# POOL's token steps without a loop, and a gather indexed by a column of the id table

## The chip, the cores and the metric

One NeuronCore of a Trainium2 chip. The metric is the device time of one execution in microseconds (us), the median of several runs. The engines are named as in the profile: PE (matrix products), DVE (vector operations), ACT (activations and scaled copies), POOL (powers here, and the DMAs with a list of row numbers) and SP (which here only issues DMAs). Each engine has its own instruction stream and waits on semaphores for the others.

## The reference

Two parts run one after the other on 2048 tokens of 256 numbers (two batches of 1024). The first is a set of conditioned layer norms, put together and sent through a small network:

```
h = _ln(x, pw_g[pathway_ids], pw_b[pathway_ids])      # a gain and a bias row per token, 250 rows to choose from
h = _ln(h, cp_g[compartment_ids], cp_b[compartment_ids])
t = _ln(x, tm_g[time_steps], tm_b[time_steps])
m, n, r = x + one small network's output each, of memory, noise and resource state
s = _ln(x, ms_g[scale_type], ms_b[scale_type])
cat = concatenate([w[0]*h, w[1]*t, w[2]*m, w[3]*n, w[4]*r, w[5]*s])
y = _ln(silu(cat @ W1 + b1) @ W2 + b2, int_g, int_be)
```

The second is a mixture of 8 experts: the logits y @ w_gate choose two experts for each token, each expert computes silu(y @ w1) * (y @ w3) @ w2 with 896 hidden numbers, and the two results are weighted and added to x.

## The kernel before

Tokens are taken in 16 tiles of 128, one token to a partition. The kernel has three stages. A short prologue loads tables and computes the conditions. The token stage takes each tile through norms, the small network, routing and a scatter of its rows into per-expert regions in HBM (routed_rows). The expert stage then reads these regions in tiles of 128 rows and adds each result into the output.

The token stage is a pipeline by hand. Each engine runs a function step(n) for n = 0 to 19, and in it does its work for several tiles at different distances from n. A helper, pipeline, writes the first 6 and the last 6 steps out and runs the 8 between them as a loop of two steps per turn; semaphore values and column numbers inside it come from registers. Every engine's token stage goes through this helper.

In step n the engines do the following, in this order.

- POOL: gather_pw for tile n+2 (the row numbers are copied from column n+2 of pw_ids to a one-wide tile pw_idx, L551, and after a wait for that copy an indirect DMA fetches each token's gain and bias row, 2 KB, into pw, L554); root_a for tile n+1 (r_a, one over a standard deviation, a power, L559); scatter for tile n-4 (two indirect DMAs, L585, once DVE has the slots, L1073); root_y for tile n-2 (r_y, L559) and exp_gap for tile n-3 (q_, L559).
- DVE: affine_a for tile n+1 (multiply and add with the gathered rows, L949 and L952, then statistics, of which st_a, L962, is the last and what root_a waits for), interleaved with slots for tile n-4; gain for tile n (L991, L992); bias_a (L966, behind r_a); row numbers (L1017); statistics of y for tile n-2 (L999 to L1006) interleaved with the routing of tile n-3 (from L1029, behind PE's logits, to L1048); bias_y (nm_y, L1012, behind r_y); and in every second step one weight subtraction, rest_of_unit (L1080), of which more below.
- ACT: copies out of PSUM, the normalisations, silu, and in every second step one cast of a weight unit (L758). Its norm_y (L705) waits for nm_y.
- PE: the transposes of tile n, the row tables' products, the ranks of tile n-4, the transposes of s1 and of y (L1342, behind norm_y), the first network for tile n-1 (L1319 to L1324), the second for tile n-2 (L1353, L1355) and the logits of tile n-3 (L1363).
- SP: the load of the transposed tokens (L439), a piece of the expert weights of about a megabyte (L460), and the copy of x to the output (L468). It waits for PE's first network of two tiles before.

The expert weights are held as a rounded half (fp16, by ACT) and the rest (bf16, by DVE, L1080, two inputs in SBUF), and this splitting runs beside the token stage, a unit of 896 columns every second step.

pw has two buffers, so that the gather of tile n+2 waits until affine_a of tile n is done. The DMAs of POOL run in a queue of their own beside SP's, on the same 16 DMA engines.

Of the kernel before, what the change touches and what calls it, by code (L numbers as in the profile page):

```python
# [13 lines left out]
I32 = mybir.dt.int32  # L14
U32 = mybir.dt.uint32

P = 128
B, S, D = 2, 1024, 256
T = B * S
NTOK = T // P  # L20
# [72 lines left out]
def pipeline(engine, body, first, last, head, tail):  # L93


    lo, hi = first + head, last - tail
    for n in range(first, lo):
        body(Tile(n // 2, n % 2))
    with engine.Fori(lo // 2, lo // 2 + (hi - lo) // 2) as pair:
        body(Tile(pair, 0).plus(lo % 2))  # L100
        body(Tile(pair, 0).plus(lo % 2 + 1))
    for n in range(hi, last):
        body(Tile(n // 2, n % 2))
# [23 lines left out]
def adaln_moe(nc, a, out, routed):  # L127
    with ExitStack() as ctx:
        def sb(name, shape, dt=F32):
            return ctx.enter_context(nc.sbuf_tensor(name, shape, dt))  # L130

        def sem(name):
            return ctx.enter_context(nc.semaphore(name))
# [11 lines left out]
        ln_gb = sb("ln_gb", [P, 2, DC])  # L145
        wgate = sb("wgate", [P, DC, E])
        pw_ids = sb("pw_ids", [P, NTOK], I32)
        pw_idx = [sb(f"pw_idx{p}", [P, 1], I32) for p in range(2)]
        minus_half = sb("minus_half", [P, NTOK])
        gates = sb("gates", [KR, 4 * D], BF16)  # L150
        shifts = sb("shifts", [KR, D], BF16)
# [158 lines left out]
        s_pw = [sem(f"s_pw{p}") for p in range(2)]  # L310
# [48 lines left out]
        meta_step = sem("meta_step")  # L359
        yo_done = sem("yo_done")  # L360
        s_add = sem("s_add")
        idx_done = sem("idx_done")
        s_pwid = sem("s_pwid")

        relay_s, relay_p, relay_v = sem("relay_s"), sem("relay_p"), sem("relay_v")
# [175 lines left out]
        def _(pool):  # L541
# [5 lines left out]
            def gather_pw(t):  # L547
                if not t.is_first(2):
                    pool.wait_ge(a_step, t.at(AN_, -AN_))
                    pool.sem_inc(relay_p, 1)  # L550
                nc.gpsimd.tensor_copy(pw_idx[t.parity][:], pw_ids[:, bass.ds(t.at(), 1)]).then_inc(idx_done, 1)  # L551
                pool.wait_ge(idx_done, t.at(1, 1))
                pool.sem_inc(relay_p, 1)
                nc.gpsimd.indirect_dma_start(  # L554
                    pw[:, t.parity, :], None, a["pw_tab"],
                    bass.IndirectOffsetOnAxis(ap=pw_idx[t.parity][:, 0:1], axis=0)).then_inc(s_pw[t.parity], 16)

            def power(o, base, exponent, s):
                nc.gpsimd.tensor_tensor(o, base, exponent, ALU.pow).then_inc(s, 1)  # L559

            pool.wait_ge(s_pwid, 16)
            gather_pw(Tile(0, 0))
            gather_pw(Tile(0, 1))
            pool.wait_ge(pro_p, 3)

# [32 lines left out]
            def add_w_x():  # L598
                pool.wait_ge(pro_a, SCALED)
                pool.wait_ge(pro_v, REST2)  # L600
                nc.gpsimd.tensor_tensor(w_x, w_in[:, 4:6, :], w_in[:, 6:8, :], ALU.add).then_inc(pro_p, 1)
                pool.wait_ge(pro_p, WX - 1)
                nc.gpsimd.tensor_tensor(w_x, w_x, w_in[:, 8:10, :], ALU.add).then_inc(pro_p, 1)

            def step(n):
                works = (2, gather_pw), (1, root_a), (-4, scatter), (-2, root_y), (-3, exp_gap)
                if isinstance(n.pair, int) and n.at() == NTOK + 1:
                    works = (-2, root_y), (-4, scatter), (-3, exp_gap)
                for lag, work in works:
                    if n.plus(lag).inside(NTOK):  # L610
                        work(n.plus(lag))
                    if n.is_first() and work == gather_pw:
                        add_w_x()
                for k, (first, last) in enumerate(GROUPS):
                    if isinstance(n.pair, int) and n.at() == k + 1:
                        pool.wait_ge(pro_v, VARXS[k])
                        power(rstd_x[:, first:last], var_x[:, first:last], minus_half[:, first:last], pro_p)

            pipeline(pool, step, 0, NTOK + 4, HEAD, TAIL)

            def add_tile(t):

# [877 lines left out]
HEAD, TAIL = 6, 6  # L1500
# [88 lines left out]
```

## Time and profile before

| | us |
|---|---|
| median of 3 runs | 460.72 (460.51 to 461.07) |
| the profiled execution | 458.31 |
| its span, first to last instruction | 456.5 |
| busy PE | 389.5 (85%) |
| busy DVE | 275.8 (60%) |
| busy ACT | 240.3 (53%) |
| busy POOL | 173.7 (38%), 176 instructions |

The token stage ends at about 157 us and the expert stage takes the rest. The mean granted clock of PE is 0.946; it is full in the looped token steps and falls between the two stages. Busy shares are means over the three stages. Times inside the trace count from the start of the span, and every timeline row has the start of an instruction, its duration, the engine and line, and in brackets the idle time of the engine just ahead of it with what ended it.

### The profile page before, as it was taken

What the parts mean: (1) busy time and instruction counts of PE and PEld (TensorE: products, weight loads), DVE (VectorE), ACT (ScalarE), POOL (GpSimd) and SP (SyncE); (2) the same over time, 40 slices, a digit from 0 to 9 for tenths busy, and PEclk for the clock granted to TensorE, in tenths of its full rate; (3) what the DMA queues carried; (4) which work ended last, traced back from release to release, by engine and by line L of the source; (5) the groups of instructions that cost most, each with busy time, mean ns of one, the idle gap of its engine ahead of it and who ended that gap; (6) DMA issues with size and microseconds to landing.
All of it is one profiled execution on the core that took longest, in us unless ns stands there. A gap on an engine that the chain in (4) does not pass through costs nothing.

```text
span 456.5 us, 10711 instructions
## 1 busy us (share of the span) xinstructions
PE 389.5 (85%) x2496; PEld 270.6 (59%) x2532; DVE 275.8 (60%) x898; ACT 240.3 (53%) x494; POOL 173.7 (38%) x176
## 2 busy tenths in 40 slices
PE   5789989999995157879779999999999999999962
PEld 3367768778874024546446666666666666666541
DVE  2888888778865788878764454544545445443420
ACT  3737666776666087777744453453544535444420
POOL 3535678777555402545532212122121221212121
PEclk9679999999999568999999999999999999999986
DMA  7976677888879642345446656465565655657581
GB/s 256 340 261 185 240 231 262 269 243 274 254 228 332 219 163 54 64 83 96 75 75 115 101 90 117 89 111 105 85 119 93 103 113 84 118 96 96 89 104 14
DMA packets 93971, 69.03 MB, mean 151 GB/s; under 512 B 71032, under 2 KB 88457, under 8 KB 93563
## 3 DMA queue, kind: packets, MB, share of 16 engines
q1 hardware_dynamic: 85338, 55.07, 47.3%
q0 software_dynamic: 8032, 13.15, 15.0%
q10 hardware_dynamic: 576, 0.53, 0.4%
q8 instruction: 10, 0.16, 0.2%
q14 instruction: 15, 0.11, 0.1%
HBM read 39.86 MB, written 12.36 MB: 114 GB/s over the span
## 4 chain that ended last, share of the span: by engine, by line
PE 49%; issue 14%; POOL 11%; DVE 9%; DMA 8%; ACT 5%; SPq 1%; POOLq 1%; DVEq 0%; ACTq 0%
PE bank L1404 15%; PE bank L1402 15%; PE bank L1403 13%; DMA both<-both 5%; POOL routed_rows L585 4%; POOL both L554 2%; POOL q_ L559 2%; PE bank L1411 2%; DVE both L1167 2%; DMA both<-routed_rows 1%; POOL r_y L559 1%; DVE both L1180 1%; POOL pw_idx L551 1%; ACT both L794 1%; PE bank L1282 1%
## 5 line engine op out<-in xcount | busy, mean ns | idle before, releaser
L1402 PE MATMUL bank<-w_all,both 128*128 x576 | 175.1, 310 | 17.4 <-DVE both L1167 7.6
L1404 PE MATMUL bank<-w_all,both 128*128 x576 | 174.7, 310 | 2.0 <-issue 0.2
L1403 PE MATMUL bank<-w_all,both 128*128 x541 | 163.2, 305 | 0.0
L627 POOL DMA_INDIRECT out_rows<-both,tok x36 | 57.7, 1603 | 186.6 <-DVE both L1196 174.3
L1402 PEld LDWEIGHTS bank<-w_all,both 128*128 128x128 f16 x576 | 56.8, 99 | 50.2 <-issue 25.6
L785 ACT CAST both<-both 128x512 f16<-128x512 f32 x72 | 40.7, 565 | 81.0 <-DVE both L1175 64.7
L1180 DVE TENSOR_TENSOR both<-both 128x512 bf16<-128x512 f32 x72 | 50.6, 703 | 48.9 <-ACT both L785 48.9
L1175 DVE TENSOR_TENSOR both<-both,bank 128x512 f32<-128x512 f32 x72 | 44.2, 614 | 56.0 <-PE bank L1404 55.0
L1404 PEld LDWEIGHTS bank<-w_all,both 128*128 128x128 bf16 x576 | 57.0, 99 | 26.9 <-issue 1.3
L1403 PEld LDWEIGHTS bank<-w_all,both 128*128 128x128 f16 x576 | 56.8, 99 | 26.5 <-issue 1.1
L778 ACT ACTIVATE both<-bank 128x512 f32<-128x512 f32 x72 | 38.9, 540 | 45.7 <-PE bank L1404 45.5
L758 ACT CAST w_all<-w_all 128x896 f16<-128x896 f32 (+1 forms) x48 | 45.0, 939 | 13.5 <-DVE w_all L1080 11.9
L1324 PE MATMUL bank<-w_all,both 128*128 128x256 f32 x192 | 47.5, 385 | 0.0
L1080 DVE TENSOR_TENSOR w_all<-w_all 128x896 bf16<-128x896 f32 (+1 forms) x38 | 42.0, 1115 | 1.8 <-ACT w_all L758 0.8
L1324 PEld LDWEIGHTS bank<-w_all,both 128*128 128x128 f32 x192 | 35.4, 190 | 4.2
L585 POOL DMA_INDIRECT routed_rows<-both,slot x28 | 28.8, 1029 | 11.7 <-issue 7.9
L635 POOL TENSOR_TENSOR w_all<-w_all 128x896 bf16<-128x896 f32 x10 | 21.3, 2128 | 29.1 <-ACT w_all L758 29.1
L794 ACT ACTIVATE both<-bank,ln_gb 128x128 f32<-128x128 f32 x74 | 29.6, 450 | 0.4 <-PE bank L1411 0.4
L1167 DVE TENSOR_TENSOR both<-both 128x256 bf16<-128x256 f32 x37 | 18.8, 509 | 16.8 <-ACT both L801 16.7
L1411 PE MATMUL bank<-ident,both 128*128 128x128 f32 x74 | 14.6, 280 | 12.6 <-DMA both<-routed_rows 12.6
L554 POOL DMA_INDIRECT both<-in_pw_tab,pw_idx x16 | 17.8, 1113 | 13.7 <-POOL pw_idx L551 13.7
L1411 PEld LDWEIGHTS bank<-ident,both 128*128 128x128 f32 x74 | 10.2, 144 | 21.0 <-DMA both<-routed_rows 10.4
(152 smaller groups left out, 495.3 us busy)
## 6 DMA issues: line engine op xcount, KB each, us to landing
w_all<-in_w_exp SPq DMA_DIRECT2D x16, 1008.0 KB
both<-routed_rows SPq DMA_DIRECT2D x38, 129.0 KB, 2.1
w_all<-in_w_exp SPq DMA_DIRECT2D x2, 2048.0 KB, 9.2
both<-in_x_t SPq DMA_DIRECT2D x16, 128.0 KB
out_rows<-w_all SPq DMA_DIRECT2D x16, 128.0 KB
w_all<-in_x SPq DMA_DIRECT2D x2, 768.0 KB, 11.5
w_all<-in_w_exp SPq DMA_DIRECT2D x1, 1280.0 KB, 7.2
both<-both SPq DMA_TRANSPOSE x72, 3.2
```

The costliest lines, as they stand in the source:

```text
L585: nc.gpsimd.indirect_dma_start(routed, bass.IndirectOffsetOnAxis(ap=slot_of(i)[:, k:k + 1], axis=0), rows_of(i)[:, k, :], None).then_inc(s ...
L627: nc.gpsimd.indirect_dma_start(out, bass.IndirectOffsetOnAxis(ap=tok[t.parity][:, 0:1], axis=0), yo[:, t.parity, :], None, compute_op=ALU. ...
L758: nc.scalar.copy(w_hi[:, bass.ds(u.at(2 * I), I)], w_all[:, bass.ds(u.at(I, SHIFT * I), I)]).then_inc(split_hi, 1)
L778: nc.scalar.activation(sg[h], bank[2 * h][:, 0:n], ACT.Silu).then_inc(sg_done[h], 1)
L785: nc.scalar.copy(hsp[h].bitcast(F16)[:, 0:n], hh[h]).then_inc(hi_done[h], 1)
L1080: nc.vector.tensor_tensor(w_lo[:, bass.ds(u.at(2 * I, I), I)], w_all[:, bass.ds(u.at(I, SHIFT * I), I)], w_hi[:, bass.ds(u.at(2 * I), I)], ...
L1175: nc.vector.tensor_tensor(hh[h], sg[h], bank[2 * h + 1][:, 0:width[h]], ALU.mult).then_inc(h_done[h], 1)
L1180: nc.vector.tensor_tensor(hsp[h].bitcast(BF16)[:, n:2 * n], hh[h], hsp[h].bitcast(F16)[:, 0:n], ALU.subtract).then_inc(lo_done[h], 1)
L1324: last = mm(o, cat[:, p, n, :], w_in[:, c, :], start=False, stop=(n == 5))
L1402: mm(o, x_hi, w(w_hi, 0), start=first, stop=False)
L1403: mm(o, x_hi, w(w_lo, 1), start=False, stop=False)
L1404: return mm(o, x_lo, w(w_hi, 0), start=False, stop=last)
```

## The change

Two things in POOL's program. The token steps are written out, all 20, in place of six, a loop of eight, and six. With the step number known when the program is built, the gather takes its row numbers from column n+2 of pw_ids itself. The copy into pw_idx, the semaphore of that copy, the wait for it and one increment of a relay semaphore are gone, and so are the two small tiles. The other engines' programs are as before, with their loops.

```diff
@@ gather_pw
                 if not t.is_first(2):
                     pool.wait_ge(a_step, t.at(AN_, -AN_))
                     pool.sem_inc(relay_p, 1)
-                nc.gpsimd.tensor_copy(pw_idx[t.parity][:], pw_ids[:, bass.ds(t.at(), 1)]).then_inc(idx_done, 1)
-                pool.wait_ge(idx_done, t.at(1, 1))
-                pool.sem_inc(relay_p, 1)
                 nc.gpsimd.indirect_dma_start(
                     pw[:, t.parity, :], None, a["pw_tab"],
-                    bass.IndirectOffsetOnAxis(ap=pw_idx[t.parity][:, 0:1], axis=0)).then_inc(s_pw[t.parity], 16)
+                    bass.IndirectOffsetOnAxis(ap=pw_ids[:, t.at():t.at() + 1], axis=0)).then_inc(s_pw[t.parity], 16)
@@ behind POOL's step(n)
-            pipeline(pool, step, 0, NTOK + 4, HEAD, TAIL)
+            for n in range(NTOK + 4):
+                step(Tile(n // 2, n % 2))
```

Also gone are the declarations of pw_idx and idx_done.

## Rows read from the trace of the kernel before

**Rows 1.** The chain of work that ended last, share of the span by engine (page).
```profile
PE 49%; issue 14%; POOL 11%; DVE 9%; DMA 8%; ACT 5%; SPq 1%; POOLq 1%; DVEq 0%; ACTq 0%
```

**Rows 2.** Looped steps: length; busy PE, PEld, DVE, ACT, POOL; PE clock, DMA share, GB/s.
```profile
65.40:121.00 55.60, 51.93 (x328) 43.83 (x329) 44.92 (x245) 38.02 (x93) 42.40 (x57) 1.00 0.81 262
```

**Rows 3.** Page, costliest groups: the gather (busy, mean ns; idle before, releaser).
```profile
L554 POOL DMA_INDIRECT both<-in_pw_tab,pw_idx x16 | 17.8, 1113 | 13.7 <-POOL pw_idx L551 13.7
```

**Rows 4.** Timeline of POOL in a long cycle (start us, duration us, [idle before, releaser]).
```profile
92.58 0.54 POOL L559 TENSOR_TENSOR q_<-euler,gap 128x1 f32<-128x1 f32 x1
93.10 0.96 POOL L551 COPY pw_idx<-pw_ids 128x1 int32 x1
94.93 1.05 POOL L554 DMA_INDIRECT both<-in_pw_tab,pw_idx  x1 [0.87 <-POOL pw_idx L551]
96.06 0.57 POOL L559 TENSOR_TENSOR r_a<-st_a,minus_half 128x1 f32<-128x1 f32 x1
97.02 1.02 POOL L585 DMA_INDIRECT routed_rows<-both,slot  x1 [0.39 <-issue]
```

**Rows 5.** Timeline of DVE in the same long cycle.
```profile
92.62 0.21 DVE L1012 TENSOR_SCALAR nm_y<-st_y,r_y 128x1 f32<-128x1 f32 x1
92.92 1.09 DVE L1080 TENSOR_TENSOR w_all<-w_all  x1
...
95.75 0.20 DVE L962 TENSOR_SCALAR st_a<-st_a 128x1 f32<-128x1 f32 x1
...
99.95 0.21 DVE L1012 TENSOR_SCALAR nm_y<-st_y,r_y 128x1 f32<-128x1 f32 x1 [0.85 <-POOL r_y L559]
```

**Rows 6.** Timeline of DVE in a short cycle, the one ahead of that.
```profile
86.21 0.21 DVE L1012 TENSOR_SCALAR nm_y<-st_y,r_y 128x1 f32<-128x1 f32 x1 [0.97 <-POOL r_y L559]
...
88.33 0.15 DVE L962 TENSOR_SCALAR st_a<-st_a 128x1 f32<-128x1 f32 x1
...
90.91 0.17 DVE L1029 MAX8 top<-bank 128x8 f32<-128x8 f32 x1 [0.50 <-PE bank L1363]
...
92.34 0.16 DVE L1048 TENSOR_TENSOR seen<-seen,oh_sum 128x8 bf16<-128x8 bf16 x1
```

**Rows 7.** Timeline of POOL in the same short cycle.
```profile
86.13 0.55 POOL L559 TENSOR_TENSOR q_<-euler,gap 128x1 f32<-128x1 f32 x1
...
87.83 1.05 POOL L554 DMA_INDIRECT both<-in_pw_tab,pw_idx  x1 [0.87 <-POOL pw_idx L551]
```

**Rows 8.** Timeline of POOL in a step already without a loop.
```profile
124.03 0.55 POOL L559 TENSOR_TENSOR r_a<-st_a,minus_half 128x1 f32<-128x1 f32 x1 [2.86 <-DVE st_a L962]
124.88 1.03 POOL L585 DMA_INDIRECT routed_rows<-both,slot  x1 [0.30 <-issue]
```

**Rows 9.** Timeline of DVE: where the first multiply stood behind the gather.
```profile
80.24 0.42 DVE L949 TENSOR_TENSOR both<-both 128x256 f32<-128x256 f32 x1 [0.26 <-DMA both<-in_pw_tab,pw_idx]
...
101.06 0.42 DVE L949 TENSOR_TENSOR both<-both 128x256 f32<-128x256 f32 x1 [0.89 <-DMA both<-in_pw_tab,pw_idx]
...
101.53 0.41 DVE L952 TENSOR_TENSOR both<-both 128x256 f32<-128x256 f32 x1
...
106.93 0.21 DVE L1012 TENSOR_SCALAR nm_y<-st_y,r_y 128x1 f32<-128x1 f32 x1 [0.68 <-POOL r_y L559]
```

**Rows 10.** Timeline of POOL: the gather that ran meanwhile.
```profile
101.44 1.05 POOL L554 DMA_INDIRECT both<-in_pw_tab,pw_idx  x1 [0.87 <-POOL pw_idx L551]
```

**Rows 11.** Timeline, all engines: a scatter issued inside a weight subtraction.
```profile
145.02 1.08 DVE L1080 TENSOR_TENSOR w_all<-w_all 128x896 bf16<-128x896 f32 x1
...
145.17 1.84 POOL L585 DMA_INDIRECT routed_rows<-both,slot  x1 [0.31 <-issue]
```

**Rows 12.** Timeline, all engines: the first matmul of the expert stage.
```profile
163.02 0.69 PE L1411 MATMUL bank<-ident,both 128*128 128x128 f32 x2 [10.34 <-DMA both<-routed_rows]
```

**Rows 13.** The gather by its line: from issue to landing.
```profile
DMA to landing us min/median/max: 3.4/5.3/8.2
```

**Rows 14.** Page, DMA queues: packets, MB, share of 16 engines.
```profile
q14 instruction: 15, 0.11, 0.1%
```

More of the change, by code:

```diff
@@ L147, in adaln_moe @@
         pw_ids = sb("pw_ids", [P, NTOK], I32)
-        pw_idx = [sb(f"pw_idx{p}", [P, 1], I32) for p in range(2)]
         minus_half = sb("minus_half", [P, NTOK])
@@ L361, in adaln_moe @@
         s_add = sem("s_add")
-        idx_done = sem("idx_done")
         s_pwid = sem("s_pwid")
```

## The prediction

> **What bounds the kernel now.** I read the chain of waits first: PE holds 49% of it, POOL 11%, DVE 9% [rows 1]. PE's share is the expert stage, which nothing here touches; POOL's lies in the token stage. So the second view is the stretch of the eight looped steps: 55.60 us, PE busy 51.93, DVE 44.92, POOL 42.40, the DMA engines 0.81 of the time [rows 2]. POOL is busy for only 76% and yet on the chain. The page's groups say why: ahead of its 16 gathers it stood 13.7 us behind the index copy [rows 3].
>
> Third, the timelines of POOL and DVE side by side. I count a cycle from one bias of y on DVE (nm_y, L1012) to the next. There are two kinds. In a long cycle DVE first does a weight subtraction (L1080), in a short one it does not. Nine cycles have POOL on the chain with a gather in them, the eight of the loop and the last ahead of it: five long, four short.
>
> In the long cycle [rows 4, 5] nm_y starts at 92.62, L1080 runs from 92.92 to 94.01, then the affine chain of the next tile ends with st_a at 95.75 + 0.20 = 95.95. POOL meanwhile does q_, the copy, the gather, which ends at 94.93 + 1.05 = 95.98. Its power r_a starts at 96.06, the first scatter at 97.02, and after two scatters and r_y DVE can start the next nm_y at 99.95, for which it stood 0.85 idle. The cycle lasts 7.33 us. The reader is to see that two strands arrive at r_a within 0.03 us of each other: POOL's (copy and gather) and DVE's (subtraction and affine chain). Shortening the first alone uncovers the second.
>
> In the short cycle [rows 6, 7] nm_y starts at 86.21 and the next at 92.62, 6.41 us on. St_a is there at 88.33 + 0.15 = 88.48; the gather ends at 87.83 + 1.05 = 88.88. POOL is late by 0.40 here. But DVE's routing has stood 0.50 for the logits of PE (L1029), it ends with L1048 at 92.50, and the nm_y of 92.62 shows no idle time at all [rows 5], where those of 86.21 and 99.95 waited on POOL. DVE and POOL reach the end of a short cycle together too.
>
> **The change part by part.** The copy goes, and with it the wait for its own result and one relay increment. The gather can start when POOL is ready for it. For a DMA behind a power operation the trace has that in a step that is already without a loop: r_a starts at 124.03, the scatter at 124.88, 0.85 later and 0.30 after the end of r_a [rows 8]. A gather so placed would start at 92.58 + 0.85 = 93.43 in the long cycle instead of 94.93 [rows 4], and at 86.13 + 0.85 = 86.98 in the short one instead of 87.83 [rows 7].
>
> In the long cycle that is inside L1080. A scatter that was issued 0.15 us into an L1080 took 1.84 us and ended at 147.01, 0.91 after that subtraction's end [rows 11]. So I let the gather end at 94.01 + 0.91 = 94.92, 1.06 earlier than now and 1.03 before st_a. That margin is its cover: only a gather held up by a further 1.03 us would cost anything. In the short cycle it ends 0.85 earlier, at 88.03, 0.45 before st_a.
>
> The Trainium skill (SBUF — State Buffer, "Who interferes with whom") says that VectorE instructions with two SBUF inputs and GpSimd instructions that read SBUF exclude each other for the whole instruction, the first to start winning. The 1.84 us agrees as far as POOL waiting for DVE goes. Read the other way it is a rule against this change, the fourth rival below.
>
> Long cycles. R_a now starts 0.08 after the gather's end; with the gather out of the way I put it 0.08 after st_a. St_a's last operation took 0.20 with the gather running beside it against 0.15 in the short cycle, so it ends 0.05 earlier as well: 95.98 for r_a, a gain of 0.08. From r_a to the scatter it is 0.96 us in the loop, where semaphore values come from registers, and 0.85 without one [rows 4, 8]: 0.11. Together 0.19. For three of the five long cycles that is all: 0.57. The first one is already without a loop on POOL: 0.08. In the fifth, DVE's first multiply stood 0.26 us for the gather's data [rows 9] and POOL was not late: 0.26 + 0.11 = 0.37. Sum 1.02.
>
> Short cycles. Three of the four: r_a comes 0.40 earlier, but the routing behind PE's logits still ends at 92.50. Bounds: 0 (DVE's own start of nm_y is the limit) to 0.12 each (it could start at 92.50). I take 0, because no idle time stands before it. In the fourth, the multiply at 101.06 stood 0.89 for the data of the gather of 94.93, the cycle ended at 106.93 and lasted 6.98. The gather's end moves 1.06 earlier, more than the 0.89, so this cycle becomes a normal one: 6.98 - 6.41 = 0.57.
>
> Index operand: a column of the 16-wide id table instead of a one-wide tile. The trace has no such gather; the scatters, which index by a column of a two-wide tile, take 1.02 against 1.05 [rows 4]. So between -0.03 and 0 a time, and 0 is taken. The new bodies on POOL are as wide as those it runs at the edges now.
>
> The sum: 1.02 + 0.57 = 1.59 us earlier at the end of the ninth cycle. The steps behind it have no gather, and POOL waits on DVE there (2.86 us before r_a, rows 8), so they move as a block, and so does the expert stage, whose first matmul waited 10.34 us for rows that the last scatters bring [rows 12]. The profiled execution took 458.31 us, which becomes 456.7. The runs' median is 460.72, 2.41 above; the same gain gives 459.1.
>
> How far the terms reach. If the gathers' data came no earlier, 0.26 and 0.57 would go and 0.76 stay; if the register time is not won, four times 0.11 goes. Upward PE is the wall: 55.60 - 51.93 = 3.67 us [rows 2] is all that these steps can lose while PE does the same work.
>
> **The rivals.** First, POOL alone set the pace. It gives 1.06 in five cycles and 0.85 in four, 8.7 us, cut by PE's wall to 3.67: 457.1. For it: POOL's place on the chain. Against it: the 0.03 us between the two strands in rows 4 and 5, and the unwaited nm_y of 92.62.
>
> Second, hidden: the copies go, but the data land when the traffic lets them. It takes 3.4 to 8.2 us from issue to landing, 5.3 in the median [rows 13], with the DMA engines at 0.81 and weight loads of a megabyte in each step. Then 0.76 us is left: 460.0, which can't be told from no change. For it: that spread. Against it: the 0.26 and 0.89 are small beside the 0.85 and 1.06 by which the gathers move.
>
> Third, slower: POOL's program becomes straight-line, six more step bodies that come from memory once instead of two that stay. The run fetches instructions by a queue of its own [rows 14]. If one fetch between two of these steps is not ahead of its use, POOL stands for about a landing time under this traffic, 5.3 us [rows 13]; it decides from where it exceeds the 1.03 of cover, and one such stall makes 5.3 - 1.03 - 1.59 = 2.7 us slower: 463.4. Against it: rows 8 come from straight-line bodies, and there only DVE was waited for. The Trainium skill (Runtime: NRT & Kernel Launch, "Instruction fetch mechanics") is on the same side: fetching runs ahead in sequence, and it is taken branches that break it.
>
> Fourth, slower by the port: the gather, once it has started ahead of the affine chain, keeps DVE's two-input multiply and add out for its whole length. That is up to 0.91 in five long and 1.05 in four short cycles, 8.75 us, less the 1.59: 467.9. Against it: the add of 101.53 [rows 9] ran beside the gather of 101.44 to 102.49 [rows 10] in 0.41 us.
>
> **How the numbers follow.** Forecast 0.50 (its own range 458.3 to 459.9: the upward bound of 0.12 three times and 0.5 for what shifts behind it; down to half of the sum); POOL alone 0.10; hidden 0.27; fetch 0.09; port 0.04. About 0.2%, 0.92 us, is what a measurement here can tell from no change. Faster is the forecast but for 0.02 of it, and POOL alone: 0.58. The same: hidden and that rest, 0.29. Slower: the two last, 0.13. The range leaves out those two and reaches past POOL's case below and the hidden case above by what the runs differ: 456.6 to 461.3.
>
> **What would show it.** Right: in the changed trace POOL has no L551, its gathers in long cycles take some 1.5 us and end near L1080's end + 0.9; r_a waits on st_a in every cycle; no L949 waits on a gather; long cycles near 7.15 us, short ones still 6.4. Wrong: short cycles under 6.2 (PE was not the limit), a power or a gather on POOL behind more than 2 us that nothing in the trace explains (fetch), L949 or L952 over 0.5 us (port), or a gain in these steps that is gone by the first matmul of the expert stage.

## The result, and the profile after

The changed kernel takes 454.80 us in the median of 4 runs (453.76 to 456.00), the kernel before 460.62 beside it (458.73 to 461.07): a ratio of 0.9882, with a 95% interval of 0.9844 to 0.9921. It is 5.8 us faster, where 1.6 was forecast, and the time lies below the forecast's range. The profiled execution took 455.34 us with a span of 453.5; that is only 2.97 below the one of before, because that one lay 2.3 below the median of its runs and this one 0.5 above. What follows compares stretches of the two profiles, and the sizes come from the medians of the experiments.

The lines of the changed kernel carry smaller numbers: on POOL the gather L554 is now L549, the power L559 is L554 and the scatter L585 is L580; on DVE and ACT every number is 4 lower. The looped steps of [rows 2], same columns (length; busy PE, PEld, DVE, ACT, POOL; clock; DMA share; GB/s):

```profile
65.40:121.00 55.60, 52.84 (x339) 44.39 (x339) 44.92 (x246) 38.86 (x94) 39.47 (x49) 1.00 0.81 263
```

POOL has 2.9 us less to do; DVE, the share of the DMA engines and their GB/s are as before. The gather's own group, answering to [rows 3] (busy, mean ns; idle before it, releasers):

```profile
L549 POOL DMA_INDIRECT both<-in_pw_tab,pw_ids x16 | 18.6, 1160 | 5.8 <-DMA pw_ids<-in_pw_ids 3.0 <-issue 2.8
```

13.7 us of idle time behind the copy are gone; 2.8 us of issue have come, besides the wait for the id table at the very start. The gathers themselves take 18.6 in place of 17.8. The long cycle that answers to [rows 4], on POOL:

```profile
92.48 0.54 POOL L554 TENSOR_TENSOR q_<-euler,gap 128x1 f32<-128x1 f32 x1 [0.21 <-DVE seen L1044]
93.28 1.37 POOL L549 DMA_INDIRECT both<-in_pw_tab,pw_ids  x1 [0.26 <-issue]
95.72 0.57 POOL L554 TENSOR_TENSOR r_a<-st_a,minus_half 128x1 f32<-128x1 f32 x1 [1.08 <-DVE st_a L958]
96.57 1.02 POOL L580 DMA_INDIRECT routed_rows<-both,slot  x1 [0.28 <-issue]
```

and the one of [rows 5], on DVE:

```profile
92.33 0.21 DVE L1008 TENSOR_SCALAR nm_y<-st_y,r_y 128x1 f32<-128x1 f32 x1
92.65 1.09 DVE L1076 TENSOR_TENSOR w_all<-w_all  x1
...
95.48 0.15 DVE L958 TENSOR_SCALAR st_a<-st_a 128x1 f32<-128x1 f32 x1
...
99.50 0.21 DVE L1008 TENSOR_SCALAR nm_y<-st_y,r_y 128x1 f32<-128x1 f32 x1 [0.58 <-POOL r_y L554]
```

The reader is to see three things. The gather starts 0.80 behind q_, inside the weight subtraction L1076 (92.65 to 93.74), and ends at 94.65, 0.91 after it. R_a starts 0.09 after the end of st_a, which takes 0.15: DVE's strand is now the later one by 0.98. From r_a to the scatter it is 0.85. The cycle lasts from 92.33 to 99.50, 7.17 us in place of 7.33.

The short cycle ahead of it, the one of [rows 6], on DVE:

```profile
86.11 0.21 DVE L1008 TENSOR_SCALAR nm_y<-st_y,r_y 128x1 f32<-128x1 f32 x1 [0.85 <-POOL r_y L554]
...
88.23 0.15 DVE L958 TENSOR_SCALAR st_a<-st_a 128x1 f32<-128x1 f32 x1
...
90.81 0.17 DVE L1025 MAX8 top<-bank 128x8 f32<-128x8 f32 x1 [0.77 <-PE bank L1359]
...
92.24 0.16 DVE L1044 TENSOR_TENSOR seen<-seen,oh_sum 128x8 bf16<-128x8 bf16 x1
```

and of [rows 7], on POOL:

```profile
86.04 0.55 POOL L554 TENSOR_TENSOR q_<-euler,gap 128x1 f32<-128x1 f32 x1
86.77 1.03 POOL L549 DMA_INDIRECT both<-in_pw_tab,pw_ids  x1 [0.18 <-issue]
...
91.71 0.56 POOL L554 TENSOR_TENSOR r_y<-st_y,minus_half 128x1 f32<-128x1 f32 x1
```

The cycle lasts 6.22 in place of 6.41. Logits and the end of the routing stand where they stood: L1025 4.70 and L1044 6.13 behind the first nm_y in both kernels. But the next nm_y starts 0.09 after the start of L1044 now, and 0.28 after it before [rows 5, 6]. What nm_y needs from POOL is r_y, and in the kernel before that was

```profile
92.01 0.58 POOL L559 TENSOR_TENSOR r_y<-st_y,minus_half 128x1 f32<-128x1 f32 x1
```

It ended at 92.59, after L1048 (92.50) and 0.03 ahead of nm_y. Now r_y ends at 92.27, ahead of the routing.

The nine cycles with a gather took 62.74 us and take 61.59, from a start that is 0.34 later (58.26 in place of 57.92). They answer one by one, before and after:

| long | short |
|---|---|
| 7.08, 6.97 | 6.42, 6.22 |
| 7.17, 6.97 | 6.41, 6.22 |
| 7.62, 7.69 | 6.98, 6.94 |
| 7.33, 7.17 | 6.41, 6.26 |
| 7.32, 7.15 | |

Two hardly moved, and a tenth, just behind them, went from 7.15 to 7.49. DVE's timeline, answering to [rows 9], shows why: the first multiply of a tile still waits for gathered rows, 1.49 us in all against 1.15.

```profile
80.25 0.42 DVE L945 TENSOR_TENSOR both<-both 128x256 f32<-128x256 f32 x1 [0.42 <-DMA both<-in_pw_tab,pw_ids]
...
100.58 0.42 DVE L945 TENSOR_TENSOR both<-both 128x256 f32<-128x256 f32 x1 [0.86 <-DMA both<-in_pw_tab,pw_ids]
...
121.47 0.42 DVE L945 TENSOR_TENSOR both<-both 128x256 f32<-128x256 f32 x1 [0.21 <-DMA both<-in_pw_tab,pw_ids]
```

And by its line the gather takes longer from issue to landing than in [rows 13]:

```profile
DMA to landing us min/median/max: 3.6/6.4/8.2
```

So much for the stage that the change is about. The rest of the program must hold what is left, and it does. The timeline of POOL in the kernel before, with its last scatter, and the first and last of the 36 additions into the output by which the expert stage ends a tile:

```profile
157.05 0.96 POOL L585 DMA_INDIRECT routed_rows<-both,last_slot  x1 [0.30 <-issue]
...
187.71 2.27 POOL L627 DMA_INDIRECT out_rows<-both,tok  x1 [2.64 <-DVE both L1196]
...
448.99 1.55 POOL L627 DMA_INDIRECT out_rows<-both,tok  x1 [6.08 <-DVE both L1196]
```

and in the changed kernel:

```profile
156.56 0.96 POOL L580 DMA_INDIRECT routed_rows<-both,last_slot  x1 [0.30 <-issue]
...
186.97 2.28 POOL L623 DMA_INDIRECT out_rows<-both,tok  x1 [2.63 <-DVE both L1192]
...
445.95 1.55 POOL L623 DMA_INDIRECT out_rows<-both,tok  x1 [6.00 <-DVE both L1192]
```

The token stage ends 0.49 earlier, the first addition comes 0.74 earlier, the last 3.04. The expert stage itself, whose program was not touched, is 2.30 us shorter between its first and last addition (261.28 and 258.98). One row of the page's part on DMAs (operation, number of issues, median us from issue to landing) differs there; in the kernel before

```profile
both<-both SPq DMA_TRANSPOSE x72, 3.2
```

and in the changed one

```profile
both<-both SPq DMA_TRANSPOSE x72, 2.5
```

These are the two transposes of each tile's hidden numbers between the expert's two products, by SP (L523 before the change): from the tile hsp to the tile ht, both in SBUF. The same bytes also keep the DMA engines less busy. In one window of the expert stage, columns as above, before and after:

```profile
187.00:446.00 259.00, 242.08 (x1667) 158.82 (x1699) 133.77 (x285) 125.06 (x256) 69.64 (x42) 0.99 0.58 97
```

```profile
187.00:446.00 259.00, 242.00 (x1672) 159.71 (x1702) 134.44 (x285) 125.17 (x256) 69.69 (x43) 0.99 0.53 97
```

97 GB/s take 0.58 of their time in the one and 0.53 in the other. (The chain of waits that answers to [rows 1] could be followed only over half of the span:

```profile
PE 43%; DMA 4%; DVE 2%; issue 2%; ACT 1%; SPq 0%; POOLq 0%; ACTq 0%
```

its shares add up to 52%, so the two chains are not compared. Where the first view breaks off like this, the stages' own ends, as above, are the way in.)

### The profile page after: what moved, and what is told of

Its sections match the earlier page's. It is cut to its first block, busy times and chain, and to the rows that moved or that the text cites. A ratio compares the mean times of both kernels' runs of the same rounds, so it can differ in the third digit from the quotient of the medians.

```text
span 453.5 us, 10622 instructions
## 1 busy us (share of the span) xinstructions
PE 387.9 (86%) x2496; PEld 270.7 (60%) x2532; DVE 274.5 (61%) x898; ACT 240.7 (53%) x494; POOL 167.7 (37%) x160
## 4 chain that ended last, share of the span: by engine, by line
PE 43%; DMA 4%; DVE 2%; issue 2%; ACT 1%; SPq 0%; POOLq 0%; ACTq 0%
PE bank L1400 15%; PE bank L1398 14%; PE bank L1399 13%; DMA both<-both 3%; PE bank L1407 1%; DMA out_rows<-both,tok 1%; DVE both L1163 1%; DVE both L1176 1%; ACT both L790 1%; DMA both<-routed_rows 0%; DVE w_all L1076 0%; SPq L502 0%; POOLq L128 0%; ACT both L797 0%; ACT w_all L754 0%
## 5 line engine op out<-in xcount | busy, mean ns | idle before, releaser
L1076 DVE TENSOR_TENSOR w_all<-w_all 128x896 bf16<-128x896 f32 (+1 forms) x38 | 42.0, 1114 | 2.2 <-ACT w_all L754 1.0
L580 POOL DMA_INDIRECT routed_rows<-both,slot x28 | 28.7, 1025 | 11.6 <-issue 7.8
L1192 DVE TENSOR_SCALAR both<-bank,weight 128x256 f32<-128x256 f32 x36 | 17.1, 476 | 7.5 <-PE bank L1400 7.5
```

Of the source, the lines that this page charges most:

```text
L1076: nc.vector.tensor_tensor(w_lo[:, bass.ds(u.at(2 * I, I), I)], w_all[:, bass.ds(u.at(I, SHIFT * I), I)], w_hi[:, bass.ds(u.at(2 * I), I)], ...
```

## The experiments

The declarations of pw_idx, gone with the change, stood ahead of most SBUF tiles. Each of its two tiles has one column but takes 32 bytes of every partition, so all that is declared behind them moved down by 64 bytes. Hsp, the transposes' source, lay 64 bytes above a multiple of 256 and now starts at one. The theory was therefore that the change does two separate things: what it does on POOL, worth about what was forecast, and a move of the tiles that speeds up the expert stage. The rival was that POOL's program does it all, and that the rest of the program gains from it by a way that the forecast missed.

**Set 1: the two halves by themselves.** Four kernels on one chip, the kernel before at 459.18. The changed kernel again, as a control:

> The changed kernel once more, beside the others of this set. Its trace gained 0.8 us in the token steps and 2.5 us behind them, where POOL's work is the same. Theory of POOL's path (what the token steps give and how the later stages fall in behind them): again 3 to 6 us under the kernel before. Theory of places (removing two small tiles moved every later tile in SBUF by 64 bytes, and DMAs of the expert stage run faster there): the same 3 to 6 us. Theory of spread (most of the first difference was one run against another): 1 to 2.5 us under, about what the token steps gave.

It took 453.87, ratio 0.9894 (0.9862 to 0.9926): 5.3 us faster, the result again.

The changed kernel with the two tiles declared as before and not used, so that every address is as before:

```diff
         pw_ids = sb("pw_ids", [P, NTOK], I32)
+        pw_idx = [sb(f"pw_idx{p}", [P, 1], I32) for p in range(2)]
```

> The changed kernel with the two small tiles declared again and unused, so that every later tile lies where it lay before the change. POOL's path: as the changed kernel within 0.5 us, 3 to 6 us under the kernel before. Places: the 2.5 us of the expert stage are lost, 0.5 to 1.5 us under the kernel before, with transposes landing in 3.2 us in the median as before instead of 2.5.

It took 457.47, ratio 0.9962 (0.9944 to 0.9981): 1.7 us faster than before. Its transposes are slow again, by the same row of its page:

```profile
both<-both SPq DMA_TRANSPOSE x72, 3.2
```

The kernel before with its two tiles, still used, declared last, so that all others lie as in the changed kernel:

```diff
-        pw_idx = [sb(f"pw_idx{p}", [P, 1], I32) for p in range(2)]
...
         tok = [sb(f"tok{p}", [P, 1], I32) for p in range(2)]
+        pw_idx = [sb(f"pw_idx{p}", [P, 1], I32) for p in range(2)]
```

> The kernel before with the two small tiles declared last instead of in the middle, so that every other tile lies where it lies after the change; POOL's program as before. Places: 2.5 us or more under the kernel before, transposes at 2.5 us. POOL's path: the same as the kernel before within 0.5 us.

It took 455.72, ratio 0.9930 (0.9905 to 0.9955): 3.5 us faster, with no instruction added, removed or moved, and

```profile
both<-both SPq DMA_TRANSPOSE x72, 2.5
```

The product of the two ratios is 0.9892, and the whole change's is 0.9894. The halves add up, and the rival is out. Where the landing is waited for is seen in the grouped waits of the expert stage, of which this is ACT's row for the cast that must not overwrite hsp before the transpose has read it (us in total, times, longest): the kernel before, the changed one, the one with the tiles put back, the one with the tiles moved.

```profile
ACT both L785 <- DMA both<-both: 16.3, 8, 2.9
```

```profile
ACT both L781 <- DMA both<-both: 10.8, 7, 2.3
```

```profile
ACT both L782 <- DMA both<-both: 18.0, 9, 2.9
```

```profile
ACT both L785 <- DMA both<-both: 12.2, 8, 2.2
```

It is 16.3 and 18.0 us where the transposes take 3.2, 10.8 and 12.2 where they take 2.5; and the longest wait falls by the 0.6 to 0.7 by which the landing does. This row goes with the gain. It isn't the gain itself, since part of it lies beside PE's work.

Last in the set, the kernel before with POOL's steps written out and the copy kept:

```diff
-            pipeline(pool, step, 0, NTOK + 4, HEAD, TAIL)
+            for n in range(NTOK + 4):
+                step(Tile(n // 2, n % 2))
```

> Half of the change: POOL's steps without a loop, the copy of the row numbers and its wait kept, tiles as before. Where the gather's end and DVE's chain arrive together, only the 0.11 us of register time in four long cycles is won: 0.4 us under the kernel before by the working of the prediction. If code without the loop by itself helps or hurts the stages behind (theory of POOL's path), 2 us or more either way.

It took 458.43, ratio 0.9975 (0.9949 to 1.0001). The interval holds both the small gain that was expected and none, so by the times it is not settled how POOL's 1.7 us divide between the loop and the copy. The cycles of its trace show the expected part: three of the long ones take 7.04, 7.21 and 7.22 us where the kernel before took 7.17, 7.33 and 7.32, and the short ones stay at 6.40 to 6.41.

**Set 2: which address counts.** Variants of the kernel before, which took 460.57 on this chip. Here no tile of the token stage moves; unused columns are put in ahead of hsp or of ht, in the part of SBUF that the expert stage lays out for itself (a column is 4 bytes of each partition). First source and destination both at multiples of 256 bytes:

```diff
+        share(48)
         hsp = [share(n) for n in width]
```

> The kernel before, with only the source tiles (hsp) and the destination tiles (ht) of the expert stage's transposes moved 192 bytes up, so that both begin on a multiple of 256 bytes in a partition, as after the change, instead of 64 above one. Theory that the place counts by the transposes: their landing goes from 3.2 to 2.5 us and the kernel is 3 to 3.5 us faster, as it was when all tiles moved. Rival that the place counts by another tile (the weights, the gathered rows, the rows read by the experts): the same as the kernel before within 0.5 us.

456.28, ratio 0.9912 (0.9881 to 0.9944), transposes at 2.5. Then the source alone; 16 more columns put the destination back to 64 bytes above a multiple:

```diff
+        share(48)
         hsp = [share(n) for n in width]
+        share(16)
         ht = [share(n) for n in width]
```

> The kernel before, with the source tiles of the transposes moved 192 bytes up, the destination tiles 256 up, so that only the source begins on a multiple of 256. If the reading side of the transposes counts: 2.5 us landing and 3 us or more faster. If the writing side counts: 3.2 us landing and no difference.

456.63, ratio 0.9928 (0.9904 to 0.9953), and

```profile
both<-both SPq DMA_TRANSPOSE x72, 2.5
```

Then the destination alone:

```diff
         hsp = [share(n) for n in width]
+        share(48)
         ht = [share(n) for n in width]
```

> The kernel before, with only the destination tiles of the transposes moved 192 bytes up, to a multiple of 256. The opposite of the run on the source: 3 us or more faster if the writing side counts, no difference if the reading side does; half of it in each if both do.

460.87, ratio 1.0009 (0.9979 to 1.0038), and

```profile
both<-both SPq DMA_TRANSPOSE x72, 3.2
```

And both at a multiple of 128 that is none of 256:

```diff
+        share(16)
         hsp = [share(n) for n in width]
```

> The kernel before, with source and destination of the transposes moved 64 bytes up: a multiple of 128, not of 256. If 128 bytes are the step that counts, 2.5 us landing and 3 us or more faster; if it is 256, 3.2 us landing and no difference.

460.06, ratio 1.000 (0.997 to 1.003), and

```profile
both<-both SPq DMA_TRANSPOSE x72, 3.2
```

So it is the source that counts, and 128 is not enough. Alignment of the source alone was worth 3.9 us, of both 4.3, where moving all the tiles had given 3.5; the three intervals overlap. One more tile moves along in this set: yo, the source of the additions into the output, lies behind ht. In the run on the source it stays 64 above a multiple, in the run on the destination it reaches one, so it is not what counts. The Trainium skill has a rule of this kind (DMA: Bandwidth & Descriptors, "How a descriptor splits into AXI transactions"): a transaction can read less than 256 bytes but must start at an address that 256 divides, so that for a descriptor that starts elsewhere the first one starts at the boundary below and fetches bytes that go unused. The runs agree with it in the place of the step, in the source being the side that counts, and in the lower DMA share for the same GB/s; no run shows the transactions themselves.

Between the first and the last addition, in the profiles of all timed kernels, the two groups don't overlap: 257.5 to 260.5 us in the eight with 2.5 or 2.7 (three of them of the changed kernel), 261.3 to 263.7 in the five with 3.2. The gain is not spread evenly over the 36 tiles. By the starts of their additions (ranges over the five and over the eight):

| additions | 3.2 us | 2.5 or 2.7 us |
|---|---|---|
| 1st to 8th | 59.53 to 59.82 | 58.85 to 59.05 |
| 8th to 28th | 141.75 to 141.93 | 141.19 to 141.33 |
| 28th to 36th | 59.85 to 61.90 | 57.39 to 60.09 |

The twenty cycles in the middle, about 7.1 us each, give only some 0.6 us for the forty transposes in them. ACT's eight waits of 16.3 us in the kernel before, too, stand between 197 and 257 us and between 421 and 436, and none in the middle.

**Set 3: is there more of it, and what became of the DMA waits.** Variants of the changed kernel, the kernel before at 459.55. The changed kernel again:

> The changed kernel, for comparison beside these: 5 to 6 us faster than the kernel before.

453.82, ratio 0.9885 (0.9853 to 0.9916). The source at a multiple of 512 (256 bytes further up):

```diff
+        share(64)
         hsp = [share(n) for n in width]
```

> The changed kernel with source and destination of the transposes 256 bytes further up, so that they begin on a multiple of 512 instead of an odd multiple of 256. If 256 is the step that counts: the changed kernel within 0.5 us. If the reading gains further at 512: transposes landing under 2.4 us and 1 us or more faster than the changed kernel.

453.52, ratio 0.9874 (0.9842 to 0.9907), transposes at 2.7: no further gain. (In the two kernels of set 2 with the source aligned it began on a multiple of 512 too, and they had 2.5.) Then the token stage's large tile x_all moved to a multiple of 256, with hsp again at one:

```diff
+        sb("ahead", [P, 56])
         w_all = sb("w_all", [P, E * WEXP + SHIFT * I])
+        sb("behind", [P, 8])
```

> The changed kernel with unused bytes ahead of and behind the large weight tile, so that the tile of x in it (the source of the copies to the output, one in each token step) begins on a multiple of 256 instead of 32 above one; the transposes' tiles stay on multiples of 256. If any DMA that reads SBUF gains from the place as the transposes do, the token steps' traffic gets lighter: the DMA share of the steps (0.80) falls by 0.02 or more and the kernel is 0.5 to 1.5 us faster than the changed one, part of the waits for gathered rows gone. If it is the transposes' own property: the changed kernel within 0.5 us.

452.71, ratio 0.9868 (0.9841 to 0.9896). The DMA share in the looped steps did not fall (0.81 in the window of [rows 2], 0.81 and 0.82 in the two profiles of the changed kernel), and the time can't be told from the changed kernel's beside it, 0.9885 (0.9853 to 0.9916). It has the lowest median of all kernels here, but no more is claimed for it.

The last run asks whether traffic sets when the gathers' rows land. Half of the early expert weights is left out of the loads beside the token steps and fetched in one DMA behind them; only the token steps are to be compared.

```diff
-PIECE = EARLY * WEXP // NTOK
+PIECE = EARLY * WEXP // NTOK // 2
...
+            sp.dma_start(w_all[:, NTOK * PIECE + SHIFT * I:EARLY * WEXP + SHIFT * I],
+                         a["w_exp"][:, NTOK * PIECE:EARLY * WEXP]).then_inc(s_rest, 16)
```

> The changed kernel with half of the weights that come beside the token steps fetched in one DMA behind them, so that the steps' weight traffic is halved. Only the token steps are to be compared. In the changed kernel's trace DVE's multiply waited 0.42, 0.86 and 0.21 us for gathered rows, and three cycles lasted 7.69, 6.94 and 7.49 us where their like took 7.17, 6.22 and 7.15: 1.58 us. Theory that the traffic sets when the rows land: from issue to landing the median falls from 6.4 to under 4.5 us and the three waits are gone, with long cycles at 7.15 and short ones at 6.22. Rival that the gathers' own latency does: 6 us again and the same waits.

The single time was 463.62. The late half is one DMA of 8064 KB behind the loads, and with the engines at 0.96 (134 to 145 us) the rows scattered in the last token steps landed late:

```profile
144.70 0.17 DVE L1017 COPY both<-small 128x2 f32<-128x2 f32 x1 [12.41 <-DMA routed_rows<-both,slot]
```

The expert stage behind took 258.9 us from its first to its last addition, as in the changed kernel. The looped steps, columns as above, and the landing of its gathers:

```profile
65.40:121.00 55.60, 54.50 (x348) 46.27 (x348) 46.03 (x259) 40.03 (x97) 38.34 (x49) 1.00 0.63 193
```

```profile
DMA to landing us min/median/max: 3.4/5.0/7.4
```

The DMA share is 0.63 against 0.81, the landing 5.0 in the median against 6.4: less of a fall than the 4.5 us and under that were expected. It is enough, though. No first multiply waits for gathered rows any more, and the cycles settle at two lengths. The nm_y of three successive steps on DVE:

```profile
84.25 0.21 DVE L1012 TENSOR_SCALAR nm_y<-st_y,r_y 128x1 f32<-128x1 f32 x1 [0.59 <-POOL r_y L557]
...
90.47 0.21 DVE L1012 TENSOR_SCALAR nm_y<-st_y,r_y 128x1 f32<-128x1 f32 x1
...
97.65 0.21 DVE L1012 TENSOR_SCALAR nm_y<-st_y,r_y 128x1 f32<-128x1 f32 x1 [0.56 <-POOL r_y L557]
```

They stand 6.22 and 7.18 apart, and from the third cycle to the ninth all others stand 6.22 to 6.23 or 7.17 to 7.18 apart. The six profiles of the changed POOL program under full traffic (the changed kernel three times, the one with the tiles put back, and the first two of this set's variants) have 0.7 to 1.9 us of such waits, two or three in each; this one, the only one of its kernel, has none. So the waits that the changed kernel has left come from the traffic beside its gathers.

## Why the prediction was wrong

**The failed step** is the end of the sum: "The steps behind it have no gather [...] so they move as a block, and so does the expert stage". It rests on the first reading, that the expert stage is what "nothing here touches". It treated the program behind the token steps as one that can only be shifted. The removal of the two tiles, though named as part of the change, got no term; it was worth 3.5 us by the kernel with the tiles moved, more than twice everything that was counted, by transposes that land in 2.5 us in place of 3.2. No rival had it either, so the range missed too. What could have been read beforehand: the page's row of 72 transposes at 3.2 us in the stage that holds most of the span, and the addresses on either side of the change.

**The counted sum was right in size by luck**, 1.59 against 1.71 measured with all addresses kept (0.87 to 2.57 by the interval of the ratio). Of its terms some held, and the errors of the others cancel:

- Long cycles, three at 0.19: they gained 0.20, 0.16 and 0.17, by the steps as worked out. The gather ended 0.91 behind the subtraction, r_a waits for st_a, and r_a to scatter is 0.85. The gather only started a little earlier behind q_ than the scatter of [rows 8] (0.80 and 0.73 against 0.85). The first cycle, put at 0.08, gained 0.11.
- Short cycles, three at 0: they gained 0.20, 0.19 and 0.15, above the bound of 0.12. The step "I take 0, because no idle time stands before it" misread [rows 5]. A row without a bracket did have a gap ahead of it, 0.12 after the end of L1048, and in the changed kernel nm_y starts before L1044's listed end. R_y from POOL (92.59) was the later of the two, so the shift of POOL's strand counted, until r_y and DVE's routing arrive together.
- The waits for gathered rows, 0.26 and 0.89, were to vanish and give 0.26 + 0.57; the 0.11 of the fifth long cycle stood with them. Those two cycles moved by +0.07 and -0.04, and a new wait of 0.21 came up in the tenth. Here the second rival was right: the gathers were issued earlier, but the landing went from 5.3 to 6.4 in the median, and the run with half the traffic shows the waits gone. This cost is no constant. The sum of such waits in the looped and neighbouring steps was 0 to 1.9 us over the profiles of these kernels, so two profiles can't price it to a tenth.

In the trace of the changed kernel the nine cycles gained 1.15 and the tenth lost 0.34. Which of these rows are typical is seen beside other profiles: six of POOL's loop with the copy (the kernel before, the one with the tiles moved, and set 2), and the six of the changed POOL program, on several chips. In the medians the four short cycles go from 6.41 to between 6.22 and 6.26, four of the long ones lose 0.10 to 0.21, and the one that lasted 7.62 goes from 7.61 to 7.79; the nine together go from 62.35 to 61.10. So the 0.37 of that long cycle is a loss of 0.19 in the medians, and the 0.57 priced a wait of one execution: the cycle of 6.98 takes 6.40 to 6.43 in the other five profiles of the loop. The short cycles, three of them put at nothing, give 0.15 to 0.19 each instead.

**The other rivals.** POOL alone, 3.67 us: no, since DVE is the later strand in long cycles and its routing limits the short ones. Instruction fetch: no power or gather of POOL in these steps stands behind a stall that the trace doesn't explain, and the idle time ahead of the gathers is 0.18 to 0.26 us. The port: the add behind the first multiply, issued 0.10 us into the gather of 86.77, took 0.41 as in [rows 9]:

```profile
86.87 0.41 DVE L948 TENSOR_TENSOR both<-both 128x256 f32<-128x256 f32 x1
```

Where a gather was issued inside the subtraction it was the gather that took longer, 1.37 against 1.03. By the Trainium skill (SBUF — State Buffer, "Who interferes with whom") the first to start keeps the other out for its whole length; the trace agrees with it for the gather issued inside the subtraction, but that a gather already under way keeps DVE out is not seen in any run here.

## What to carry to other kernels

A removed declaration is a change of its own where tiles are laid out one behind the other: list the addresses before and after, and look at the DMAs, here the transposes, whose source in SBUF comes to a multiple of 256 bytes or leaves one, in stages that the edit doesn't touch too. To part such an effect from the edit, keep the declaration in one kernel and move it to the end in another; two runs settle it. A wait that one profile shows is no term of a sum before a second profile shows it too. And a row without idle time is no proof that its engine set the pace: compare its start with the end of the row ahead of it.

## What the hardware showed that was not expected

- A DMA transpose from SBUF to SBUF (128 partitions, 1024 and 768 two-byte numbers in each) lands in 2.5 us in the median when its source starts at a multiple of 256 bytes in the partition, and in 3.2 when it starts 64 or 128 bytes above one. Sources on a multiple of 512 had 2.5 in three kernels and 2.7 in one. The destination's address made no difference (64 above a multiple of 256, or on one). For 72 transposes together the 0.7 us were worth 3.5 to 4.3 us of 460; most tiles do not wait for the landing.
- A gather issued 0.63 us into a 1.09 us subtraction on DVE took 1.37 and ended 0.91 behind it, and the scatter of [rows 11] ended 0.91 behind its own: both ended by the subtraction's end and not by their own start.
- Issuing a gather about a microsecond earlier, at a DMA share of 0.81, moved its landing hardly at all: from issue to landing the median was 5.0 to 5.5 us in the six profiles with the copy and 6.1 to 6.4 in the six without. At a share of 0.63 it landed 1.4 us sooner after its issue.
